# Silu times up on GpSimd, the row casts on GpSimd, and the first unit amid the output projection, in a recurrent block with an FP4 MLP

## What was changed

- The bf16 cast of the normed rows, `xnb <- xn`, is a `tensor_copy` on GpSimd instead of a DMA issued by GpSimd.
- The norm over heads is done in one part, for all 8 chunks, after the last chunk. Before it was done in two parts, and six of the eight chunks were normed at the end of the recurrent stage. ScalarE now norms two chunks in front of the roundings of each of the jobs 1 to 4, and moves the tiles of the output projection from job 6 on (before: from job 3).
- TensorE computes unit 0 between tiles 9 and 10 of the output projection.
- For units 2 to 43 ScalarE copies up out of PSUM into `US` (the buffers of `sE`), beside the silu into `GS`; GpSimd multiplies the two into `XB`. Units 0 and 1 stay as before. ScalarE's silu runs two units ahead of the roundings (before: one), and TensorE gets a PSUM buffer back after ScalarE's copy.
- GpSimd's product of job q waits until Vector is done with job q-2, and its store of unit u-3 comes after the product of unit u.
- The down projection waits for the weights of its last six tiles (n from 16 on) only when it comes to them.

The diff, cut to its core:

```diff
-            sp.wait_ge(xnb_cast[p % 2], 16 * (p // 2 + 1))
+            sp.wait_ge(xnb_cast, p + 1)
...
-                vec.wait_ge(xnb_cast[p % 2], 16 * (p // 2))
+                vec.wait_ge(xnb_cast, p - 1)
...
-            pool.dma_start(xnb[p % 2][:, :], xn[p % 2][:, :]).then_inc(xnb_cast[p % 2], 16)
+            pool.tensor_copy(xnb[p % 2][:, :], xn[p % 2][:, :]).then_inc(xnb_cast, 1)
...
-    PARTS = [(0, NCh - 2), (NCh - 2, NCh)]
...
+    def normed(c):
+        act.wait_ge(bia_ready, 1)
+        act.wait_ge(rw_squared, NH)
...
-            if c == NCh - 1:
-                head_rstd(0)
             sigmoids(c)
...
-        for c in range(3):
-            normed(0, c)
         squares(NH - 2)
-        for c in range(3, NCh - 2):
-            normed(0, c)
         squares(NH - 1)
...
+    US = sE
...
+    mid_d_job = max(q for q, job in enumerate(JOBS) for part in job if part[0] == "d" and part[2] < 2048)
     last_d_job = max(q for q, job in enumerate(JOBS) for part in job if part[0] == "d")
...
+    hp_ready = sem("hp_ready")
+    VH = 2
+
+
+    def h_free(eng, u):
+        if u < VH:
+            eng.wait_ge(h_ready, u + 1)
+        else:
+            eng.wait_ge(hp_ready, u - VH + 1)
+
+    def up_free(eng, u):
+        if u < VH:
+            eng.wait_ge(h_ready, u + 1)
+        else:
+            eng.wait_ge(up_ready, u - VH + 1)
...
-        for u, (n, c0, w, ti) in enumerate(UNITS):
+
+        for u in range(VH, NU):
             q = q_of_unit[u]
-            nt = 1024 // w
-            pool.wait_ge(q_out[q % 3], outs(q))
-            pool.dma_start(hqT_d.ap()[ti:ti + nt, :, c0:c0 + w].rearrange("a p n -> p a n"),
-                           HT[u % 2][:, :].rearrange("p (a n) -> p a n", a=nt)).then_inc(hqT_out[u % 2], 16)
-            if n == 5 and ti in (2, 4):
-                pool.wait_ge(gateup_done, last_unit[2 + ti // 2] + 1)
-                load_h(pool, ti - 2, hq_early)
-                load_h(pool, ti - 1, hq_early)
+            pool.wait_ge(silu_ready, u + 1)
+            pool.wait_ge(up_ready, u - VH + 1)
+            pool.wait_ge(rounded, q - 3)
+            pool.wait_ge(q_ready, q - 2)
+            pool.tensor_tensor(XB[q % 4][:, 0:1024], GS[u % 2][:, :], US[u % 2][:, :],
+                               OP.mult).then_inc(hp_ready, 1)
+            if u >= 3:
+                store_h(u - 3)
+        for u in range(NU - 3, NU):
+            store_h(u)
...
+    def store_h(u):
+        n, c0, w, ti = UNITS[u]
+        q = q_of_unit[u]
+        nt = 1024 // w
+        pool.wait_ge(q_out[q % 3], outs(q))
+        pool.dma_start(hqT_d.ap()[ti:ti + nt, :, c0:c0 + w].rearrange("a p n -> p a n"),
+                       HT[u % 2][:, :].rearrange("p (a n) -> p a n", a=nt)).then_inc(hqT_out[u % 2], 16)
+        if n == 5 and ti in (2, 4):
+            pool.wait_ge(gateup_done, last_unit[2 + ti // 2] + 1)
+            load_h(pool, ti - 2, hq_early)
+            load_h(pool, ti - 1, hq_early)
...
     def pe_G():
-        head_product(1, P1)
+        pe.wait_ge(gst_ready, 2)
+        pe.matmul(P1[:, 0:2 * NCh], blk[:, :], gst[:, :], start=True, stop=True).then_inc(heads_summed, 1)
...
-        for i in range(NT):
-            off = D * (i % 2)
...
+        for i in range(10):
+            project(i)
         pe.wait_ge(xqT_in, 16)
-        pe.wait_ge(gme_ready, 2)
...
-        for u, (n, c0, w, ti) in enumerate(UNITS):
-            ps = PS[(u + 1) % 2]
-            nt = 1024 // w
-            if u == 1:
-                pe.wait_ge(s_moved, NT)
-            if u >= 2:
-                pe.wait_ge(silu_ready, u - 1)
-                pe.wait_ge(h_ready, u - 1)
-            if ti == 0:
-                landed(pe, last_w_job[n])
...
+        pe.wait_ge(gme_ready, 1)
+        gate_up(0)
+        for i in range(10, NT):
+            project(i)
+        pe.wait_ge(s_moved, NT)
+        for u in range(1, NU):
+            gate_up(u)
...
         def silu(u):
             act.wait_ge(gateup_done, u + 1)
             if u >= 2:
-                act.wait_ge(h_ready, u - 1)
+                h_free(act, u - 2)
             act.activation(GS[u % 2][:, :], PS[(u + 1) % 2][:, 0:1024], AF.Silu).then_inc(silu_ready, 1)
-
-        head_rstd(1)
+            if u >= VH:
+                act.wait_ge(s_out[0], 16 * (NT // 2))
+                act.wait_ge(s_out[1], 16 * (NT // 2))
+                act.copy(US[u % 2][:, :], PS[(u + 1) % 2][:, 1024:2048]).then_inc(up_ready, 1)
+
+        head_rstd()
         rounds(0)
-        for c in range(NCh - 2, NCh):
-            normed(1, c)
-        rounds(1)
-        rounds(2)
-        for q in range(3, NLEAD):
-            for i in (2 * (q - 3), 2 * (q - 3) + 1):
-                if i < NT:
-                    move_s(i)
-            if q == NLEAD - 1:
+        for q in range(1, 5):
+            normed(2 * q - 2)
+            normed(2 * q - 1)
+            rounds(q)
+        rounds(5)
+        for q in range(6, NLEAD):
+            if q == 11:
                 silu(0)
+            for i in (2 * (q - 6), 2 * (q - 6) + 1):
+                move_s(i)
             rounds(q)
+        silu(1)
         for u in range(NU):
-            if u + 1 < NU:
-                silu(u + 1)
+            if u + 2 < NU:
+                silu(u + 2)
             rounds(q_of_unit[u])
...
         def maxima(q):
             u = unit_of_job[q]
-            if u is not None:
+            if u is not None and u >= VH:
+                vec.wait_ge(hp_ready, u - VH + 1)
+            elif u is not None:
                 vec.wait_ge(silu_ready, u + 1)
                 if q >= 4:
...
     def pe_D():
         pe.wait_ge(silu_ready, NU - 1)
-        pe.wait_ge(h_ready, NU - 1)
-        landed(pe, last_d_job)
+        up_free(pe, NU - 2)
+        landed(pe, mid_d_job)
         for i in range(NT):
             ps, off = PS[(i // 2 + 1) % 2], D * (i % 2)
             if i < 4:
@@ -1046,10 +1068,12 @@
                 pe.wait_ge(hq_in[i % 4], 16 * (i // 4))
             if i == 2:
                 pe.wait_ge(silu_ready, NU)
-                pe.wait_ge(h_ready, NU)
+                up_free(pe, NU - 1)
             if i >= 4:
                 pe.wait_ge(f_ready, i - 3)
             for n in range(NNC):
+                if i == 0 and n == 16:
+                    landed(pe, last_d_job)
                 for q in range(2):
                     last = pe.matmul(ps[:, off + 512 * q:off + 512 * (q + 1)], hqT[i % 4][:, 128 * n:128 * (n + 1)],
```

More of the change, by code:

```diff
@@ L200, in build_nc @@
     xn_ready = sem("xn_ready")
-    xnb_cast = [sem("xnb_cast0"), sem("xnb_cast1")]
+    xnb_cast = sem("xnb_cast")
     xn_turned = [sem("xn_turned0"), sem("xn_turned1")]
@@ L376, in normed, with head_sums @@
-    def normed(part, c):
-        act.wait_ge(bia_ready, part + 1)
-        act.wait_ge(rw_squared, 2 * (c + 1))
+    def head_sums():
+        vec.wait_ge(rw_squared, NH)
+        vec.tensor_add(gst[:, 0:NCh], bass.AP(rsum, 0, [[2 * NCh, 128], [2, NCh]]),
+                       bass.AP(rsum, 1, [[2 * NCh, 128], [2, NCh]])).then_inc(gst_ready, 1)
+        vec.tensor_add(gst[:, NCh:], bass.AP(rsq, 0, [[2 * NCh, 128], [2, NCh]]),
+                       bass.AP(rsq, 1, [[2 * NCh, 128], [2, NCh]])).then_inc(gst_ready, 1)
@@ new lines, in head_moments, with head_scales @@
+    def head_moments():
+        vec.wait_ge(heads_summed, 1)
+        vec.tensor_scalar(gme[:, :], P1[:, 0:2 * NCh], 1.0 / NEL, None, OP.mult).then_inc(gme_ready, 1)
+        vec.wait_ge(gme_ready, 1)
+        vec.tensor_mul(gms[:, :], gme[:, 0:NCh], gme[:, 0:NCh]).then_inc(gms_ready, 1)
+        vec.wait_ge(gms_ready, 1)
+        vec.tensor_sub(gva[:, :], gme[:, NCh:], gms[:, :]).then_inc(gva_ready, 1)
+    def head_scales():
+        vec.wait_ge(grs_ready, 1)
+        vec.tensor_mul(scl[:, :], grs[:, :], lng[:, :]).then_inc(scl_ready, 1)
+        vec.wait_ge(scl_ready, 1)
+        vec.tensor_mul(gmb[:, :], gme[:, 0:NCh], scl[:, :]).then_inc(gmb_ready, 1)
+        vec.wait_ge(gmb_ready, 1)
+        vec.tensor_sub(bia[:, :], lnb[:, :], gmb[:, :]).then_inc(bia_ready, 1)
@@ L379, in normed, with head_rstd @@
+    def head_rstd():
+        act.wait_ge(gva_ready, 1)
+        act.activation(gln[:, :], gva[:, :], AF.Ln, bias=lneps[:, 0:1]).then_inc(gln_ready, 1)
+        act.wait_ge(gln_ready, 1)
+        act.activation(grs[:, :], gln[:, :], AF.Exp, scale=-0.5).then_inc(grs_ready, 1)
+    def normed(c):
+        act.wait_ge(bia_ready, 1)
+        act.wait_ge(rw_squared, NH)
         act.activation(nrm[:, S * c:S * (c + 1)], nrm[:, S * c:S * (c + 1)], AF.Identity,
                        bias=bia[:, c:c + 1], scale=scl[:, c:c + 1]).then_inc(nrm_ready, 1)
[L382 to L386, removed]
@@ L465, in vec_R @@
         vec.wait_ge(edge_set, NCh)
+        vec.wait_ge(xnb_cast, NP)
         for b in range(2):
             vec.wait_ge(xn_turned[b], 16 * NT // 2)
-            vec.wait_ge(xnb_cast[b], 16 * NP // 2)
         vec.wait_ge(const_set, 11)
@@ L526, in pe_S @@
```

(59 more changed lines are left out.)

## What the kernel has to compute

```python
xn = layernorm(x)
# recurrent layer: mixes with the row before, three products, a scan over the rows
r, k, v = mix_r(xn) @ W_r.T, mix_k(xn) @ W_k.T, mix_v(xn) @ W_v.T
rwkv = sigmoid(r) * wkv_scan(k, v, time_decay, time_first)
# norm of each head of 64 channels over all rows and its channels
normed = (rwkv - mean) * rsqrt(var + 1e-5) * ln_gamma + ln_beta
s = normed @ W_o.T
# MLP: every operand rounded to FP4 in blocks of 16 along the contracted dimension
#   scale = max(max|block| / 6, 1e-12); q = nearest of (0 .5 1 1.5 2 3 4 6) * sign * scale
h = silu(q(xn) @ q(w_gate).T) * (q(xn) @ q(w_up).T)       # 2816 wide
out = x + s * silu(q(h) @ q(w_down).T)
```

## Baseline

| what | value |
|---|---|
| median of 3 runs | 1097.65 us |
| profiled execution, its own time | 1096.87 us |
| its span, slowest core (cores: 1082.3 to 1095.8) | 1095.8 us |
| busy PE | 733.4 us (67%) |
| busy Vector (DVE) | 877.0 us (80%) |
| busy ScalarE (ACT) | 621.9 us (57%) |
| busy GpSimd (POOL) | 90.3 us (8%) |
| chain that ended last: DVE, PE | 46%, 16% |
| mean granted TensorE clock, core 0 | 0.919 of full |

### One profiled run, no edit

The page is one execution under the profiler, slowest core; times in us unless marked ns, Lnnn a source line. Parts: engine busy times, 40 slices in busy tenths (PEclk is TensorE's granted clock), DMA queues, the critical chain, the costliest instruction groups (busy, mean ns, idle before and its releaser), DMA issues.

```text
span 1095.8 us, 10530 instructions; the slowest of 8 cores (1082.3 to 1095.8 us)
## 1 busy us (share of the span) xinstructions
PE 733.4 (67%) x3208; PEld 328.2 (30%) x3268; DVE 877.0 (80%) x718; ACT 621.9 (57%) x520; POOL 90.3 (8%) x141
## 2 busy tenths in 40 slices
PE   0000146677778632779578877687877887899997
PEld 0000012233333211335443333233333333344443
DVE  3779899999999967997999999999999999322222
ACT  7764987888887867756544455554445555111011
POOL 3100000000000000100000000000000001111110
PEclk9999988889899765998799899999999999899999
DMA  9996456323220059999645455545554548787771
GB/s 205 131 284 159 136 133 116 30 29 30 29 22 9 1 137 289 243 281 278 164 125 144 144 144 130 126 139 135 144 144 129 126 108 173 231 282 242 246 251 77
DMA packets 211160, 162.81 MB, mean 149 GB/s; under 512 B 179088, under 2 KB 179088, under 8 KB 211104
## 3 DMA queue, kind: packets, MB, share of 16 engines
q1 hardware_dynamic: 172688, 109.87, 40.7%
q0 software_dynamic: 38416, 52.27, 20.2%
HBM read 92.37 MB, written 36.70 MB: 118 GB/s over the span
## 4 chain that ended last, share of the span: by engine, by line
DVE 46%; issue 17%; PE 16%; DMA 9%; ACT 9%; SPq 1%; DVEq 1%; ACTq 0%; POOL 0%; POOLq 0%
PE P L1054 14%; DVE QO L984 9%; DVE AM L962 8%; DMA s_d<-sE 5%; DVE XB L957 4%; DVE RA L974 4%; DVE At L642 3%; DMA xt<-x 2%; DVE Bt L615 2%; DVE kmax L334 2%; DVE mC L440 1%; DVE DD L656 1%; DVE DD L654 1%; DVE BE L634 1%; DMA wdT<-QO 1%
## 5 line engine op out<-in xcount | busy, mean ns | idle before, releaser
L903 PE MATMUL P<-wT,xqT 128*128 128x512 bf16 (+1 forms) x1510 | 328.7, 377 | 89.2 <-DVE XB L957 87.9
L903 PEld LDWEIGHTS P<-wT,xqT 128*128 128x128 bf16 x1536 | 152.8, 101 | 264.9 <-issue 128.7
L912 ACT ACTIVATE XB<-XB,big 128x2048 f32<-128x2048 uint16 (+2 forms) x58 | 111.0, 1914 | 196.9 <-DVE XB L976 196.8
L506 PE MATMUL P<-mix_k,wk 128*128 128x512 bf16 x249 | 70.0, 445 | 177.8 <-DVE mix_k L444 132.3
L1054 PE MATMUL P<-wdT,hqT 128*128 128x512 bf16 x690 | 153.3, 382 | 7.3 <-DMA wdT<-QO 6.6
L962 DVE TENSOR_REDUCE AM<-XB 128x128 f32<-128x2048 f32 (+2 forms) x58 | 126.1, 2174 | 7.8 <-DVE XB L957 7.6
L976 DVE SCALAR_TENSOR_TENSOR XB<-XB,RA 128x2048 f32<-128x2048 f32 (+2 forms) x58 | 126.5, 2182 | 6.0
L984 DVE SCALAR_TENSOR_TENSOR QO<-QU,SA 128x2048 bf16<-128x2048 bf16 (+2 forms) x58 | 126.1, 2175 | 6.5 <-ACT QU L917 6.5
L917 ACT ACTIVATE QU<-XB,nbig 128x2048 uint16<-128x2048 f32 (+2 forms) x58 | 111.0, 1914 | 8.5
L1073 DVE TENSOR_TENSOR YO<-FS,sL 128x1024 f32<-128x1024 f32 x16 | 19.6, 1225 | 110.6 <-ACT FS L1065 94.9
L1054 PEld LDWEIGHTS P<-wdT,hqT 128*128 128x128 bf16 x704 | 69.3, 99 | 91.3 <-issue 9.7
(11 more groups left out here) (114 smaller groups left out, 834.7 us busy)
## 6 DMA issues: line engine op xcount, KB each, us to landing
XB<-wg SPq DMA_DIRECT2D x22, 512.0 KB, 4.5
XB<-wu SPq DMA_DIRECT2D x22, 512.0 KB, 4.0
hqT_d<-HT POOLq DMA_DIRECT2D x44, 256.0 KB, 2.6
hqT<-hqT_d SPq DMA_DIRECT2D x12, 704.0 KB, 5.8
xt<-x SPq DMA_DIRECT2D x16, 512.0 KB, 10.4
s_d<-sE POOLq DMA_DIRECT2D x16, 512.0 KB, 7.3
XB<-wd SPq DMA_DIRECT2D x16, 512.0 KB, 5.1
xL<-x SPq DMA_DIRECT2D x16, 512.0 KB, 6.9
```

The lines of the kernel that those rows point to most:

```text
L506: last = pe.matmul(ps[:, p_off + 512 * q:p_off + 512 * (q + 1)], wch[w][c % 2][:, 128 * j:128 * (j + 1)], mix[w][:, S * j + t_off + 512 * ...
L903: last = pe.matmul(ps[:, 1024 * g + w * a:1024 * g + w * (a + 1)], xqT[:, D * (ti + a) + 128 * j:D * (ti + a) + 128 * (j + 1)], wT[n % 3][ ...
L912: act.activation(XB[q % 4][:, 0:NW[q]], XB[q % 4][:, :].bitcast(U16)[:, 1:2 * NW[q]:2], AF.Identity, bias=big[:, 0:1], scale=UP).then_inc( ...
```

## Timing with the edit

Run time went down by 5.7%.

| what | before | after |
|---|---|---|
| median | 1098.03 us (6 runs) | 1035.22 us (6 runs, 1029.25 to 1042.5) |
| ratio after to before | | 0.9429, 95% interval 0.9396 to 0.9462 |
| profiled execution, span of the slowest core | 1095.8 us (core 0) | 1035.3 us (core 1) |
| busy Vector | 877.0 us | 844.1 us |
| busy GpSimd | 90.3 us | 202.3 us |

The account below looks back on a forecast made before the run. Vector was taken to bound the units. 1097.65 - 58 (products) + 3 (TensorE) + 6 (spill) + 8 (order) + 2 (casts) - 4 (split wait) = 1054.65, so 1055 us; 8 times in 10 between 1037 and 1079.

Parts of the forecast that it names:

- the step that failed: Norm over heads and output projection: the new order, with projection and its copies starting later, was charged 8 us.
- The products: Units: taking 42 of 44 products from Vector to GpSimd brings the period from 9.58 towards 8.19 us, up to 58 us won.
- 3 us given back by TensorE: Units: TensorE, at 7 to 8.75 us a unit close behind Vector's 8.19 us, gives back some 3 us.
- 6 us spilled into Vector: Units: GpSimd's product spills a little into Vector's work, 0.1 to 0.2 us each, 6 us lost.
- The price of GpSimd: GpSimd's product in the units: estimated at 2.5 us, from one to three times Vector's 1.22 us.
- The strongest way to the other side: Units: GpSimd's product takes 5.8 us, shutting Vector out of scaling beyond 3.8 us; +26 us, about 1130 us; slower given 0.09.
- The two reasons that the forecast gave: Output projection begins some 25 us later, its copies three jobs later; ScalarE waits for unit 2 before rounding unit 0; 8 us.
- The down projection: Down projection: it waited 6.6 us for its last weights; the split wait gives about 4 us back.
- The casts: Rows: casts on GpSimd free DMA but can hold up Vector's small operations, 2 us lost.

## Looking back

### Why the direction was right and the time was outside the range

The kernel went from 1098.03 to 1035.22 us mainly because 42 of the 44 products of silu and up left Vector, whose chain sets the pace of the units. With only the products put back on Vector (ScalarE's copy, the earlier release of the PSUM buffers and the order of the norm kept) the kernel took 1085.35 us, 47 to 50 us more. The forecast was 1055 us, with 1037 as the lower bound; the step that failed is the 8 us that it charged for the new order of norm and projection, which won 6.5 to 8 us instead.

**The products: right in sum.** The forecast had 42 x 1.39 = 58 us won, less 3 us given back by TensorE and 6 us spilled into Vector, so 49 us. The run with the products back measured 47 to 50 us for the whole. In the stretch of units alone it is 45 to 46 us: the period is 9.58 us on Vector and 8.26 us on GpSimd while the weight tile beside the unit is a full one. The two losses were not those forecast. TensorE gave nothing back that the rows show: Vector's maxima wait for nothing in these periods. The spill was 0.07 us a period, in the scale operation. What was lost is in the four last, narrow units, which gain nothing (28.1 us from the first to the last against 27.3 before, by core medians): there GpSimd's 2.36 us and Vector's scale and two-input operations stand in each other's way. That the sum came out so near is in part luck.

**The price of GpSimd: right.** The estimate was 2.5 us and the profile has 2.36 us, from a guess of one to three times Vector's 1.22 us that no row stood behind.

**The strongest way to the other side: the mechanism is real and was not reached.** This rival had a slow product and Vector shut out of its scaling for all that goes beyond 3.8 us. With each product done twice the kernel took 1083.07 us, 45 to 48 us more, and the scaling was shown with 3.39 instead of 2.29 us, in step with GpSimd's end. This agrees with the Trainium skill, SBUF (State Buffer), section "Who interferes with whom": a Vector instruction with two SBUF inputs and a GpSimd instruction that reads SBUF lock each other out, one with at most one SBUF input does not, as long as it is outside the modes that use two ports; here the maxima stayed at 2.27 us and the reciprocal at 0.95 us beside GpSimd. The scale operation, which has one SBUF input too, was held: up to 1.33 instead of 0.20 us. Whether it runs in such a mode no run shows. So the window is not 3.8 us up to the scaling but 2.4 us up to the scale operation, and a single product of 5.8 us would have cost more than the 2.0 us a period that the rival had: it would end 6.0 us after the maxima begin, with scale, reciprocal and scaling still to come, some 3.5 us late (an estimate from the rows of one period; no run has it). The change pays since GpSimd's product waits for Vector's last two-input instruction and so lies beside the maxima.

**The norm and the projection: the step that failed.** The forecast charged the new order 8 us, since the projection starts later and ScalarE waits for unit 2. With the order of before put back (norm in two parts, tiles moved from job 3 on, unit 0 behind the projection) the kernel took 1043.35 us: the new order wins 6.5 to 8 us. The forecast had put down only costs, and the win was 17 us by job 12. Before, ScalarE normed six chunks (2 x 6.05 us) ahead of the last squares, and Vector sat 5.42 us in job 0 for their sums; it also waited 1.7 to 2.5 us and then 4.38 us for ScalarE in the last chunk. Without these waits and those small operations the maxima of job 1 begin 13 us earlier than with the order of before (409.1 against 422.2 us, by core medians), and those of job 12 16.7 us earlier.

The loss is there too, about as large as forecast, and by another way. From job 12 to job 14 the new order takes 24.0 to 32.1 us, the old one 18.1. The weight jobs 10 to 13 can be written to `wdT` only once the projection is over (it lies over `nrm`), and that end moved from 508 to 519 us (core medians, old order and new). SyncE's queue stood behind it, and Vector idled 4.9 to 8.7 us for a weight tile of job 14. On the slowest core another 5.57 us went in job 12, where ScalarE had to copy a tile of the projection that TensorE did after unit 0. The two reasons that the forecast gave matter little by themselves. The projection began 14 us later on the slowest cores and not 25. ScalarE's wait for unit 2 put the rounding of unit 0 off by 2.8 us, but jobs 14 to 16 took 18.1 us against 18.7 to 19.8 with the old order. At job 14 the new order leads by 9.0 us, and it still does at the last job.

**The down projection: right mechanism, a little small.** The forecast was 4 us for the split wait. With the wait up front again the kernel took 1041.04 us, 4 to 6 us more. The trace of the changed kernel has 7.07 us of products done ahead of the wait. Its last weights also landed sooner after Vector began them: 11.2 us on the slowest core (868.36 to 879.60), where before it was 17.1 us (917.01 to 934.09) and 15.0 to 21.5 us over the cores. With the wait up front they took 6.3 to 18.2 us, in the median 11.6. So this gain does not come from the split wait; which part of the change brings it, no run shows.

**The casts: right sign, too small.** The forecast was 2 us lost. With the casts issued as DMAs again the last pair of rows began 0.8 to 7.2 us earlier over the eight cores, in the median 5.8 us. A cast of 1.9 us begins just ahead of Vector's two-input bias operation of 0.16 us and holds it for 1 to 1.7 us in each of the later pairs. Of this loss 2.5 us are left at the last write by core medians; the one run took 1030.18 us, 5 us less than the median of the changed kernel and within its spread.

The parts measured singly, 47 to 50 for the products, 6.5 to 8 for the order and 4 to 6 for the wait, less 2.5 to 5 for the casts, make 53 to 61 us. So 2 to 10 of the 62.8 are not put down to a part. Each of these differences is uncertain by about 5 us. The forecast missed by 20 us: about 15 in the order of norm and projection (8 charged, 7 won), up to 2 in the wait, next to nothing in the products; the casts went the other way, and the rest, some 5 us or more, stays open.

### What to carry to other kernels

Work that leaves the engine whose chain sets the pace is worth its duration and its hand-over, if its new place lies beside instructions that it doesn't collide with. Let GpSimd wait for Vector's last two-input instruction, and count the window up to the first instruction that the rows show stretched, which here was a short one with a single input. Small operations count too: one on 2 elements a partition is held nearly as long as a cast of 2048 takes. When an order of stages is changed, read what the old order costs from its idle rows before charging the new one, and follow each buffer that the moved stage keeps occupied, to the queue that then stands still. And look at all cores before taking a stage's gain from the slowest one: here it showed a lead of 1 us where the median of the cores has 9.

### What the runs showed of the hardware

- GpSimd took 2.36 us for an f32 product of 128x1024, where Vector took 1.22 us, and 1.9 us for a cast of 128x2048 from f32 to bf16.
- The lock between Vector and GpSimd works both ways. This GpSimd product, shown from 873.07 us, took 3.11 instead of 2.36 us behind Vector's scaling, and Vector's next two-input instruction then 3.38 instead of 1.22 us behind GpSimd:

```profile
872.74 1.23 DVE L998 SCALAR_TENSOR_TENSOR XB<-XB,RA 128x1024 f32<-128x1024 f32 x1
873.07 3.11 POOL L853 TENSOR_TENSOR XB<-GS,sE 128x1024 f32<-128x1024 f32 x1
873.88 3.38 DVE L1006 SCALAR_TENSOR_TENSOR QO<-QU,SA 128x1024 bf16<-128x1024 bf16 x1
```

- Vector's f32 TENSOR_SCALAR on 128x64, with one SBUF input, took 1.33 instead of 0.20 us beside the same kind of product, while TENSOR_REDUCE and RECIPROCAL kept their times.
- The wait for that lock is shown as duration, so it also counts as busy: Vector's 8 bias operations took 8.1 us among the rows of the changed kernel and 1.3 us before.
- TensorE's mean granted clock from 600 to 820 us was 0.92 to 0.96 of full on the eight cores before and 1.00 on all eight after; TensorE's idle time per unit went from as much as 2.5 us to about 1.2 us, and the same 32 matmuls of a unit took 7.07 us throughout, where before some units took 8.75 us. The shorter idle time is not shown to be the cause: with the order of before and the products on GpSimd, six cores had 1.00 in this stretch and two 0.94. Below is this stretch of before and of after (PE busy and count, PEld, DVE, ACT, POOL, granted clock, DMA share, GB/s):

```profile
600.00:820.00 220.00, 171.96 (x713) 72.34 (x725) 208.48 (x139) 113.03 (x69) 16.66 (x24) 0.94 0.53 138
```

```profile
600.00:820.00 220.00, 190.27 (x864) 82.53 (x862) 211.79 (x133) 154.32 (x106) 83.16 (x54) 1.00 0.57 157
```
